# Laying the first expert weights by expert, and moving recurrence steps, one-hot tiles and low parts between engines in a vision tower

### What does this kernel compute?

```python
def _L0_ffn_ref(x, v_w, v_b, gate_w, gate_b, w1, b1, w2, b2, out_w, out_b, bk_scale):
    ...
    def bk_green_diag(a):          # two recurrences along the 16 places, d = a_i - 1/c
        ...
    v = jnp.clip(x @ v_w + v_b, -V_MAX, V_MAX)
    a = (-2.0 + v).astype(jnp.complex64) - 1j
    G = bk_green_diag(a)
    feats = jnp.stack([G.real, G.imag], axis=-1)
    logits = x @ gate_w + gate_b
    probs = jax.nn.softmax(logits, axis=-1)
    topv, topi = jax.lax.top_k(probs, K)          # 2 of 8 experts
    ...
    h = jax.nn.gelu(jnp.einsum('bnd,edf->bnef', x, w1) + b1)   # w1: 8 x 192 x 768
    y = jnp.einsum('bnef,efd->bned', h, w2) + b2
    ffn_out = jnp.einsum('bne,bned->bnd', comb, y)
    spec_out = jnp.clip(feats, -FEAT_CLAMP, FEAT_CLAMP) @ out_w + out_b
    return ffn_out + bk_scale * spec_out

h = _L0_tok_ref(x, ...)                       # shifted patches, layer norm, one projection
h = h + _L0_attn_ref(_layernorm(h), ...)      # attention with grouped weights
h = h + _L0_ffn_ref(_layernorm(h), ...)
```

### What was edited?

`w1` is laid by expert, with its four parts side by side (`w1p`), so the experts whose space is free early (6 and 7) are loaded before the token projection ends and the others behind it. ScalarE makes the high parts in the order of `HIGHS`. GpSimd subtracts the low parts of only four experts' last 64 rows (`THIN_POOL`), all behind the residual sum `p_hb`; those of the other four come from accumulating transfers. The bias rows share the space of the normalised rows `hnTa` and `hnTb`, so the copies into those wait for the bias transfers (`d_bias`). The value column is spread by one VectorE operation (`vx`) and one matrix product instead of transpose, copy and transfers. GpSimd takes nine steps of the recurrence (six ahead of its table product, three behind it) and VectorE seven. ScalarE makes 4 of the 16 one-hot tiles, by a square and a relu each. Three counts of filler products change: 13 to 8, none to 4, and 4 to 7.

```diff
 WARM = 18
-ON_POOL = 4
+ON_POOL, AT_FIRST = 9, 6
+OFF_ACT = 4
 EDGE = 96
...
 PAIRS = E // 2
-BR = 96
+BR = E
+AH, AL, BH, BL = range(4)
+HIGHS = ((6, AL), (7, AL), (6, BL), (7, BL), (0, AL), (1, AL), (0, BL), (1, BL),
+         (2, AL), (3, AL), (2, BL), (3, BL), (4, BL), (5, BL), (4, AL), (5, AL))
+THIN_POOL = (6, 7, 0, 1)
+LOW_DMAS = 6
 EPS = 1e-5
...
-        sizes = [2 * TOKENS, TOKENS, 2 * D, CHUNKS * (D + 1), D, P, 900]
+        sizes = [2 * TOKENS, TOKENS, 2 * D, CHUNKS * (D + 1), D, P, 840]
         with ExitStack() as lent:
...
                                   for n in ("qah", "qal", "qbb", "qbl"))
+        with ExitStack() as lent:
             gah, gal, gbb, gbl = (lent.enter_context(nc.sbuf_tensor(n, [P, VGE], F32R))
...
-        w1ah = sb("w1ah", [P, E, F], F32R)
-        w1al = sb("w1al", [P, E, F])
-        w1bh = sb("w1bh", [P, E, F], F32R)
-        w1bl = sb("w1bl", [P, E, F])
-        b1r = sb("b1r", [BR, E * F // BR])
-        b1h = sb("b1h", [BR, E * F // BR], F32R)
-        b1l = sb("b1l", [BR, E * F // BR], F32R)
+        w1p = sb("w1p", [P, E, 4, F])
+        w1r = w1p.bitcast(F32R)
         starts = [sum(sizes[:i]) for i in range(len(sizes) + 1)]
...
         hnTb = sb("hnTb", [HI + 1, TOKENS])
+        b1r = hnTa[0:BR, 0:F]
+        b1h = hnTb[0:BR, 0:F].bitcast(F32R)
+        b1l = hnTa[32:32 + BR, 0:F].bitcast(F32R)
         wqa = spot[5]
...
         vcl = sb("vcl", [P, TILES])
-        vT = sb("vT", [TILES, P])
+        vx = sb("vx", [P, TILES, E])
+        places = sb("places", [P, PLACES])
+        offsq = sb("offsq", [P, OFF_ACT, P])
         lg = sb("lg", [P, TILES, E])
...
             sp.dma_start(scales[E:E + 3, :], bk.partition_broadcast(3)).then_inc(S["s_bk"], 16)
-            sp.dma_start(b1r[:, :], bias1).then_inc(S["d_b1"], 16)
-            def thin_weights(g):
+            sp.dma_start(b1r, bias1).then_inc(S["d_b1"], 16)
+            def first_weights(g):
+                pair = slice(2 * g, 2 * g + 2)
+                sp.dma_start(w1p[:, pair, AL, :], w1[pair, 0:LO, :].rearrange("e p f -> p e f")).then_inc(d_wa[g], 16)
                 for i in range(2):
-                    sp.dma_start(w1bl[i * HI:(i + 1) * HI, 2 * g:2 * g + 2, :],
-                                 w1[2 * g:2 * g + 2, LO:D, :].rearrange("e p f -> p e f")).then_inc(d_wb[g], 16)
-            for g in range(1, PAIRS):
-                thin_weights(g)
+                    sp.dma_start(w1p[i * HI:(i + 1) * HI, pair, BL, :],
+                                 w1[pair, LO:D, :].rearrange("e p f -> p e f")).then_inc(d_wb[g], 16)
+            first_weights(3)
             sp.wait_ge(S["t_sum"], 1)
-            for g in range(PAIRS):
-                sp.dma_start(w1al[:, 2 * g:2 * g + 2, :],
-                             w1[2 * g:2 * g + 2, 0:LO, :].rearrange("e p f -> p e f")).then_inc(d_wa[g], 16)
+            first_weights(0)
+            first_weights(1)
             sp.wait_ge(S["pe_vg"], 2)
-            thin_weights(0)
+            first_weights(2)
...
             pool.wait_ge(S["p_clear"], 2)
-            pool.memset(gbl[HI:P, :].bitcast(F32), 0.0).then_inc(S["p_clear"], 1)
-            pool.wait_ge(S["p_clear"], 3)
-            for i, g in enumerate((gah, gal, gbb, gbl)):
-                pool.memset(g[:, VG:VGE].bitcast(F32), 0.0).then_inc(S["p_clear"], 1)
-                pool.wait_ge(S["p_clear"], 4 + i)
             def low_parts(src_a, src_b, ah, al, bb, bl, high, done):
...
-            def low_of_pair(rows, minus_high, made):
-                pool.wait_ge(S["a_hi"], made)
-                pool.dma_start(rows, minus_high.bitcast(F32), accum_op=ALU.add).then_inc(S["d_lo"], 16)
+            def low_of_pair(g, low, rows):
+                pool.wait_ge(S["a_hi"], HIGHS.index((2 * g + 1, low)) + 1)
+                pool.dma_start(w1p[0:rows, 2 * g:2 * g + 2, low, :], w1p[0:rows, 2 * g:2 * g + 2, low - 1, :],
+                               accum_op=ALU.add).then_inc(S["d_lo"], 16)
             pool.wait_ge(S["d_b1"], 16)
-            pool.tensor_copy(b1h[:, :], b1r[:, :]).then_inc(S["p_b1"], 1)
+            pool.tensor_copy(b1h, b1r).then_inc(S["p_b1"], 1)
             pool.wait_ge(S["p_b1"], 1)
-            pool.tensor_tensor(b1l[:, :], b1r[:, :], b1h[:, :].bitcast(F32), ALU.subtract).then_inc(S["p_b1"], 1)
+            pool.tensor_tensor(b1l, b1r, b1h.bitcast(F32), ALU.subtract).then_inc(S["p_b1"], 1)
             pool.wait_ge(S["p_b1"], 2)
-            low_of_pair(w1al[:, 0:2, :], w1ah[:, 0:2, :], 2)
+            pool.wait_ge(S["t_sum"], 1)
+            pool.memset(gbl[HI:P, :].bitcast(F32), 0.0).then_inc(S["p_clear"], 1)
+            pool.wait_ge(S["p_clear"], 3)
+            for i, g in enumerate((gah, gal, gbb, gbl)):
+                pool.memset(g[:, VG:VGE].bitcast(F32), 0.0).then_inc(S["p_clear"], 1)
+                pool.wait_ge(S["p_clear"], 4 + i)
+            low_of_pair(3, AL, P)
+            low_of_pair(0, AL, P)
             low_parts(wga[:, :], wgb[:, :], gah[:, 0:VG], gal[:, 0:VG], gbb[:, 0:VG], gbl[:, 0:VG], "a_g1", "p_g1")
-            low_of_pair(w1al[:, 2:4, :], w1ah[:, 2:4, :], 4)
...
-            for g in range(2, PAIRS):
-                low_of_pair(w1al[:, 2 * g:2 * g + 2, :], w1ah[:, 2 * g:2 * g + 2, :], 2 * g + 2)
-            for i, e in enumerate((2, 3, 4, 5, 6, 7, 0, 1)):
-                pool.wait_ge(S["a_hi"], E + i + 1)
-                pool.tensor_tensor(w1bl[0:HI, e, :], w1bl[0:HI, e, :], w1bh[0:HI, e, :].bitcast(F32),
+            for e in THIN_POOL:
+                pool.wait_ge(S["a_hi"], HIGHS.index((e, BL)) + 1)
+                pool.tensor_tensor(w1p[0:HI, e, BL, :], w1p[0:HI, e, BL, :], w1p[0:HI, e, BH, :],
                                    ALU.add).then_inc(S["p_lo"], 1)
+            pool.wait_ge(d_wb[2], 32)
+            pool.wait_ge(S["p_lo"], len(THIN_POOL))
+            low_of_pair(1, AL, P)
+            low_of_pair(1, BL, HI)
+            low_of_pair(2, BL, HI)
             for i, b in enumerate((b1h, b1l)):
-                pool.dma_start(w1bl[HI + i:HI + i + 1].rearrange("o e f -> o (e f)").rearrange(
-                    "o (p n) -> o p n", p=BR), b[:, :].bitcast(F32)).then_inc(S["d_bias"], 16)
+                pool.dma_start(w1p[HI + i:HI + i + 1, :, BL, :], b.bitcast(F32)).then_inc(S["d_bias"], 16)
+            low_of_pair(2, AL, P)
...
             grown(pool.memset(first_row[:, :, 2], -1.0))
-            pool.wait_ge(S["d_v"], 32)
-            grown(pool.tensor_scalar(slope[0:IMAGES, :], v2[0:IMAGES, :], -2.0, None, ALU.add))
-            grown(pool.tensor_scalar(slope[IMAGES:P, :], v2[IMAGES:P, ::-1], -2.0, None, ALU.add))
-            grow_chain(0, ON_POOL)
+            pool.wait_ge(S["a_vT"], 2)
+            grow_chain(0, AT_FIRST)
...
                                ALU.mult).then_inc(S["p_tabr"], 1)
+            grow_chain(AT_FIRST, ON_POOL)
...
             act.wait_ge(S["s_qkv"], 32)
-            act.wait_ge(S["p_clear"], 3)
+            act.wait_ge(S["p_clear"], 2)
             high_parts(wqa[:, 0:2 * D], wqb[:, 0:2 * D], qah[:, :], qbb[:, :], qbl[:, :], "a_q1")
...
-            def high_w1(c):
-                e = c % E
-                if c < E:
-                    act.wait_ge(d_wa[e // 2], 16)
-                    act.activation(w1ah[:, e, :], w1al[:, e, :], ACT.Copy, scale=-1.0).then_inc(S["a_hi"], 1)
-                else:
-                    act.wait_ge(d_wb[e // 2], 32)
-                    act.activation(w1bh[:, e, :], w1bl[:, e, :], ACT.Copy, scale=-1.0).then_inc(S["a_hi"], 1)
+            def high_w1(start, stop):
+                for e, low in HIGHS[start:stop]:
+                    if low == AL:
+                        act.wait_ge(d_wa[e // 2], 16)
+                    else:
+                        act.wait_ge(d_wb[e // 2], 32)
+                    act.activation(w1r[:, e, low - 1, :], w1p[:, e, low, :], ACT.Copy, scale=-1.0
+                                   ).then_inc(S["a_hi"], 1)
...
-            high_w1(0)
-            high_w1(1)
+            high_w1(0, 5)
             for f in range(2):
...
                 if f == 0:
+                    high_w1(5, 6)
                     high_rows(0, b7)
                     mixed_weights()
-                    high_w1(2)
-                    high_w1(3)
+                    high_w1(6, 8)
...
             share_values(1)
-            high_w1(4)
+            high_w1(8, 9)
             take_groups(1)
-            high_w1(5)
+            high_w1(9, 10)
             score_exp(0)
-            high_w1(6)
-            high_w1(7)
+            high_w1(10, 12)
             take_weights(0)
-            high_w1(10)
-            high_w1(11)
+            high_w1(12, 14)
             score_exp(1)
...
             take_weights(1)
-            high_w1(12)
+            high_w1(14, 15)
             for f in range(2):
...
                 if f == 0:
-                    high_w1(13)
+                    high_w1(15, 16)
+                    act.wait_ge(S["d_bias"], 32)
```

(71 more changed lines are left out.)

### What did one profiled run look like?

One profiled execution on the slowest core, in us unless ns is written; L12 is line 12 of the kernel. 1 busy time (PEld: TensorE's weight loads), 2 busy tenths in 40 slices (PEclk: granted clock), 3 DMA queues, 4 the chain that ended last, 5 costly groups with the idle time before them and its releaser, 6 DMA issues.

```text
span 232.7 us, 4112 instructions
## 1 busy us (share of the span) xinstructions
PE 200.4 (86%) x1173; PEld 172.1 (74%) x1174; DVE 144.3 (62%) x450; ACT 94.6 (41%) x217; POOL 96.3 (41%) x106
## 2 busy tenths in 40 slices
PE   8899999987999569972867999999999999999830
PEld 8899886356878446721356899999999999999730
DVE  5899996796468996389896344444454445454500
ACT  2352261478997444421244033443334333353300
POOL 6000053119002633996653044654565465644250
PEclk9999997699999987596788799999999999999995
DMA  6999998975165859900100412233121422233100
GB/s 194 308 362 410 238 231 229 399 153 102 35 138 101 170 167 390 383 20 0 35 17 21 152 17 43 34 37 48 19 51 19 51 33 42 43 37 44 17 5 5
DMA packets 14051, 27.93 MB, mean 120 GB/s; under 512 B 2953, under 2 KB 8071, under 8 KB 14040
## 3 DMA queue, kind: packets, MB, share of 16 engines
q1 hardware_dynamic: 8312, 20.15, 27.3%
q0 software_dynamic: 4528, 6.84, 17.5%
q10 hardware_dynamic: 1200, 0.79, 1.0%
HBM read 21.42 MB, written 3.54 MB: 107 GB/s over the span
## 4 chain that ended last, share of the span: by engine, by line
PE 56%; DVE 26%; DMA 6%; ACT 4%; issue 4%; SPq 1%; POOL 1%; DVEq 0%; POOLq 0%
PE psE L1425 17%; PE psT L1418 5%; PE psT L1405 3%; DMA attn<-in_mult_w_dram 3%; PE psT L1411 3%; DVE early L764 3%; PE psT L1412 3%; PE psT L1407 3%; PE psT L1406 3%; DVE early L778 3%; DVE early L770 2%; PE bank L1172 2%; DVE qk L1069 2%; DVE shared L1021 1%; PE bank L1446 1%
## 5 line engine op out<-in xcount | busy, mean ns | idle before, releaser
L1425 PE MATMUL psE<-attn,qk 128*128 x240 | 44.9, 338 | 1.0 <-DVE qk L1101 1.0
L1425 PEld LDWEIGHTS psE<-attn,qk 128*128 128x128 f32 x240 | 39.9, 196 | 2.5 <-issue 1.6
L716 ACT ACTIVATE qk<-psT 128x384 f32<-128x384 f32 x40 | 19.2, 479 | 51.2 <-PE psT L1418 49.4
L1101 DVE COPY qk<-psT 128x384 f32<-128x384 f32 x40 | 20.4, 552 | 14.5 <-PE psT L1418 14.5
L1192 PE MATMUL psT<-early,X 128*128 128x193 f32 (+1 forms) x128 | 22.2, 327 | 0.0
L1192 PEld LDWEIGHTS psT<-early,X 128*128 128x128 f32 (+1 forms) x128 | 21.1, 190 | 0.0
L401 POOL TENSOR_TENSOR w1bl<-w1bl,w1bh 64x768 f32<-64x768 f32 x8 | 14.3, 1800 | 11.8 <-ACT w1bh L559 11.8
L1405 PE MATMUL psT<-w1ah,xan 128*128 x40 | 17.7, 443 | 1.3 <-ACT xbh L712 1.2
L449 POOL DMA_INDIRECT xg<-hn_rows,cur x11 | 10.9, 987 | 18.3 <-DVE cur L1119 18.3
L1418 PE MATMUL psT<-cst,qk 128*128 128x128 f32 x120 | 16.3, 272 | 0.0
L524 ACT ACTIVATE early<-X 128x1024 f32<-128x1024 f32 (+1 forms) x8 | 8.5, 1057 | 19.2 <-DVE early L778 9.8
(11 more groups left out here) (342 smaller groups left out, 449.2 us busy)
## 6 DMA issues: line engine op xcount, KB each, us to landing
attn<-in_w_dram SPq DMA_DIRECT2D x8, 576.0 KB, 8.0
X<-in_pixels_dram SPq DMA_DIRECT2D x6, 512.0 KB, 11.5
w1bl<-in_w_dram SPq DMA_DIRECT2D x8, 384.0 KB, 9.7
w1al<-in_w_dram SPq DMA_DIRECT2D x4, 768.0 KB, 8.0
w1al<-w1ah POOLq DMA_DIRECT2D x4, 768.0 KB, 6.5
attn<-in_mult_w_dram SPq DMA_DIRECT2D x6, 480.0 KB, 10.4
X<-in_pixels_dram SPq DMA_DIRECT2D x2, 384.0 KB, 8.2
hn_rows<-hn ACTq DMA_DIRECT2D x2, 384.0 KB, 11.3
```

Source lines behind the costliest of these rows:

```text
L716: act.activation(hg.rearrange("p (c n) -> p c n", c=FC)[:, :, rows], (b0, b1)[part][:, 0:FH].rearrange("p (n c) -> p c n", c=FC), ACT.Gelu ...
L1101: dve.tensor_copy(hT[:, 3 * part:3 * part + 3, :].rearrange("p c n -> p (c n)"), (b2k, b3)[part][:, 0:FH]).then_inc(S["v_hgT"], 1)
L1425: mm = pe.matmul(b4[:, 0:D], hT[:, c, :], w2s[:, bass.ds(e * FC + c, 1), :], start=(c == 0), stop=(c == FC - 1))
```

### How long did it take before?

| | before |
|---|---|
| time, median of 3 | 235.4 us (233.37 to 236.14) |
| profiled execution: its own time, its span | 234.53 us, 232.7 us |
| busy: TensorE, VectorE, ScalarE, GpSimd | 200.4, 144.3, 94.6, 96.3 us |
| chain that ended last: TensorE, VectorE, DMA, ScalarE | 56%, 26%, 6%, 4% of the span |
| mean granted TensorE clock | 0.92 |

### Did it help?

Run time went up by 1.6%.

The changed kernel took 237.8 us in the median of 20 runs against 234.9 us of 20 runs before; the ratio is 1.0164, with a 95% interval of 1.0134 to 1.0194. Every ratio in this document is taken over the fast runs alone, those within 1.5% of their kernel's fastest, and is not the quotient of the medians given beside it, which is 1.012 here. The profiled execution has a span of 236.6 us (232.7 before), and VectorE is busy for 139.9 us instead of 144.3.

The account below looks back on a forecast made before the run. One chain, mostly on VectorE between 68 and 120 us, sets the time up to the expert loop, then TensorE; 4.2 - 0.7 + 0.9 + 0.85 + 0.6 - 0.3 = 5.5 us gained, to 229.9 us, range 226.5 to 233.5.

Parts of the forecast that it names:

- 4.2 us for subtractions that leave GpSimd: On the chain before the expert loop: small VectorE operations no longer held up by long GpSimd subtractions, 4.2 us gained.
- the prediction's way to end slower: Normalised-row copies wait for bias transfers queued behind about 1.5 MB of accumulating transfers: 8 us stall, 238 us; slower 0.05.
- 0.7 us returned by the moved subtractions: Right after the residual sum (58.7 us): VectorE operations disturbed by the four subtractions run there, 0.7 us lost.
- 0.9 us from eight fillers instead of 13: TensorE held by 13 filler products until 47.1 us, rows ready at about 46.0; with eight, about 0.9 us gained.
- One-hot tiles: Four of 16 one-hot tiles leave VectorE: a quarter of 3.41 us, 0.85 us gained.
- recurrence: Seven recurrence steps instead of eight ahead of the first low part: 0.6 us gained.
- value column: The new spread of the value column adds 0.3 us.
- the 5 us forecast: GpSimd starts its nine recurrence steps some 5 us earlier and should be done in time.

### Why was the prediction wrong?

**The measured outcome and its cause.** The change made the kernel slower by 1.6% (by the medians of 237.8 and 234.9 us, by 1.2%) because the copies of the normalised rows now wait for the bias rows, which share their space, and the bias transfers landed up to 13.0 us after their issue. VectorE stood idle for 5.33 us and ScalarE for 6.4. With the two bias transfers put ahead of two others in GpSimd's queue and nothing else changed, nobody waited for them and the kernel took 230.3 us, 0.977 of the time before. With the bias rows in space that is used only later, and therefore in other shapes, it took 230.1 us; there about 1.4 us of the gain came ahead of the wait, where a GpSimd subtraction was shorter and filler products ran at a higher clock. So the rest of the change gave about 2%, and the wait took it back and 1.6% more. That both kernels come within 0.4 us of the forecast 229.9 us is in part luck: the terms below missed in both directions.

**The step that failed.** The sum counted 4.2 us for subtractions that leave GpSimd, four of which were "turned into accumulating transfers", and set nothing against those transfers. The wait behind them stood only in the prediction's way to end slower, with a stall of 8 us and 238 us, and that had a chance of 5%. The time there was right within 0.2 us, and the stall nearly so (237.8 against 230.3 us with the transfers moved ahead), though the 8 us had not been worked out from rows. The sum could have been finished from rows of before: 1.5 MB at 6.5 us per 768 KB is 13 us; begun at about 72 us, where the kernel before issued its third such transfer, that is 85, and 3 us more for the bias is 88. As an estimate from rows of before, VectorE was to need its rows about 4 us earlier than at 89.2, the time it copied them then (1.05 + 0.7 + 1.2 us of the forecast, and 0.85 for a second variance of 1.02 us that it left out). The wait was therefore the likely case. It ended some 3 us later than this, at 90.78. One reason is in the rates: transfers of 64 rows moved at half the rate of those of 128. Granted clock, share of the DMA engines and GB/s are the last three columns of these stretches, the kernel before and then after:

```profile
74.00:79.00 5.00, 4.11 (x26) 3.81 (x24) 4.36 (x8) 3.46 (x5) 3.75 (x3) 1.00 1.01 199
```

```profile
80.00:84.00 4.00, 3.89 (x23) 2.82 (x24) 3.44 (x16) 2.45 (x6) 0.00 (x0) 1.00 1.00 94
```

In both stretches only GpSimd's queue moved data, and the engines were fully busy; with 128 rows they moved 199 GB/s, with 64 rows 94. As an estimate from these rates, the 768 KB in 64-row transfers took 8.4 us instead of 4. The Trainium skill, in "SBUF — State Buffer", section "Door 1: The DMA port swizzle", says that partitions 0 to 63 reach only 8 of the memory's 16 ports for transfers. The rates agree with that, but no run here isolates it.

**What the wait cost.** The copy came 1.6 us later than before (90.78 against 89.17), the clipped value column 3.8 us later (100.64 against 96.87). The other 2.2 us came behind the wait. The second half's normalisation stands behind it on VectorE (its rows were turned from 94.3 us on, 91.5 before), and TensorE, idle for 6.33 us, came back at a granted clock of 0.50, that is 1.2 GHz. The first gate products, after and then before:

```profile
91.61 0.57 PE L1370 MATMUL psT<-wgate,hnTa 128*128 128x9 f32 x2 [6.33 <-DVE hnTb L860]
```

```profile
89.99 0.36 PE L1342 MATMUL psT<-wgate,hnTa 128*128 128x9 f32 x2
```

Routing and recurrence then won back 1.9 us: the first low part stood at 120.59 us against 118.76. At the start of the loop 1.7 us were lost again (its second group of products began at 140.65 us, before at 137.16). The chain there, after and then before:

```profile
132.94 4.14 PE psE L1458 x12
137.08 0.32 PE psT L1440
```

```profile
130.89 3.63 PE psE L1425 x12
134.53 0.18 PE psT L1405
```

The loop ran at the lower clock until 139.5 us. Whether this part belongs to the wait is open: with the bias rows in space of later use the same twelve products took 3.64 us, as before the change, but with the bias transfers put ahead, where nobody waited either, 4.14 us in an execution of 233.8 us, 3.5 us above that kernel's median.

**Small VectorE operations held up by GpSimd: right.** Forecast were 4.2 us. The four went from 1.25, 0.92, 1.43 and 1.81 us to 0.22, 0.24, 0.17 and 0.38, together 4.4 us less, and a second variance from 1.02 to 0.17. With all eight subtractions back on GpSimd such operations took 0.92 to 2.18 us again. The Trainium skill, in "SBUF — State Buffer", section "Who interferes with whom", says that GpSimd shares a pair of ports with VectorE, taken for a whole instruction, and that VectorE operations with two inputs in this memory, or in some fast modes, wait for it; operations that ended as a subtraction ended (77.54 and 77.46 us) agree. About 1.0 us of the gain on the one-hot pair was given back: its sums came sooner, but seven filler products at the lower clock (3.10 us) stood ahead of the rank products, and VectorE waited 1.58 us for those instead of 0.58. The change also made one such wait that the forecast did not have: with the bias rows staged as 8 rows of 768 instead of 96 rows of 64, their GpSimd subtraction took 1.79 us instead of 0.32, and a VectorE operation beside it, at 36.86 us, 1.65 us instead of 0.17.

**0.7 us returned by the moved subtractions: too dear.** Two operations lost 0.68 and 1.23 us at 60 to 64 us, but TensorE turned the first half's weights at 73.56 us against 73.55, so nothing was left of it.

**0.9 us from eight fillers instead of 13: nothing in the changed kernel.** The rows were turned at 47.14 us against 47.12. The eight ran at the lower clock, 0.42 us each; of the 13 most had run at the higher one, 3.83 us in all. The forecast counted products and left out at which clock each would run. With the bias rows in space of later use the eight ran at the granted clock of 1.00, took 1.90 us, and the rows were turned at 45.11 us. What set the clock there is not shown.

**One-hot tiles, recurrence, value column: right.** Twelve tiles took 2.72 us instead of 3.41 (0.7 won, 0.85 forecast); seven steps took 4.5 us instead of 5.35 for eight (0.85 won, 0.6 forecast); the spread cost 0.24. GpSimd began its steps 1.5 us after the clipped value column instead of 6.8, the 5 us forecast, and had finished the nine at 112.8 us, 3.3 us before VectorE went on with them.

### What carries over to other kernels?

A buffer that is shared to save space turns the last reader of the old contents into a releaser. If that reader is a transfer, add up the whole queue ahead of it, at the rate that transfers of the same shape show, from issue to landing, and compare with the moment at which the new contents are ready; where it is late, move it up in the queue first. A price that stands in the prediction's own counter-case deserves the same sum as the main case before it gets its chance.

### What did the runs show of the hardware?

Accumulating transfers of 64 rows moved 94 GB/s at full engine share, those of 128 rows 199. A transfer of 24 KB behind them took 11.7 and 13.0 us, ahead of them 3.4 and 4.3. Where the copies no longer waited, a store of the normalised rows took 20.09 us on the chain, against 9.7 and 12.8 us for the two stores before the change, and held the first gather by about 1.3 us. The last accumulating transfer and the load of the second weights ran beside it; which of them held it is not shown.
